# A 16-expert layer joined to the attention before it, latent stages reordered, six unread products

### What is the reference?

```python
x = x + jnp.tanh(g_xattn[2]) * _L2_xattn_ref(_layernorm(x), ctx_1024, ...)   # 16 heads, rotary
x = x + jnp.tanh(g_ffn[2]) * _L2_ffn_ref(_layernorm(x), ...)
x = x + jnp.tanh(g_xattn[3]) * _L3_xattn_ref(ctx_1024, _layernorm(x), mask, ...)
x = x + jnp.tanh(g_ffn[3]) * _L3_ffn_ref(_layernorm(x), ...)

def _L2_ffn_ref(x, gate_w, w1, w3, w2, sw1, sw3, sw2):      # 16 experts, top 4, and a shared one
    probs = softmax(xf @ gate_w.T)
    top_w, top_idx = top_k(probs, 4)
    combine = zeros(T, 16).at[rows, top_idx].set(top_w / sum(top_w))
    act = silu(einsum('td,ehd->teh', xf, w1)) * einsum('td,ehd->teh', xf, w3)
    moe_out = einsum('ted,te->td', einsum('teh,edh->ted', act, w2), combine)
    return moe_out + silu(xf @ sw1.T) * (xf @ sw3.T) @ sw2.T

def _L3_xattn_ref(x, latents, mask, ...):                   # latents = layernorm(x) of the stream
    q = ln @ W_q                                            # 2 heads of 64
    k, v = split(concatenate([xn @ W_kv, ln @ W_kv], axis=1))
    qn, kn = rmsnorm(q, q_gamma) * SCALE, rmsnorm(k, k_gamma)
    attn = softmax(where(full_mask, qn @ kn.T, neg))
    return (attn @ v) @ W_out + b_out

def _L3_ffn_ref(x, fast_b, w_fc, w_proj, u, v, gate):       # ternary weights, 512 hidden
    h = _bitlinear(x, w_fc) + gate * (x @ v.T @ fast_b.T @ u.T)
    r = maximum(h, 0)
    return _bitlinear(r * r, w_proj)
```

### Which lines change?

Layer 5 (the tail) becomes part of layer 2, so that the barrier between them is gone. The first half's stats, normalisation, turn, logits and choice go into steps 9 to 12 of the third attention. `unit_vector` is split in two, other stages move by a few units, and the second half's turn and logits follow the first expert units. In the layer before, some norm and rotary pieces move by one to three steps. In the latent stages the bias rows are written ahead into a bank of their own (`OUT_BANK`), the values come after the last down product, the second half's turn comes ahead of the up products and its scores ahead of the down products, which are split in two. `idle_products_tensor` puts two products that nobody reads behind the first half's output products and four behind the second half's.

```diff
-        LAYERS = (0, 1, 2, 5)
+        LAYERS = (0, 1, 2)
@@ attend_tensor
+                if A.rope and s == 10:
+                    pe.wait_ge(a_v, 2 * TILES)
+                    four_turn(pe, F_NORM, h_half(0), 5)
+                elif A.rope and s == 11:
+                    logits_tensor(pe, 0)
@@ attend_vector
+                if A.rope and s == 9:
+                    v.wait_ge(a_x, TILES + FOUR)
+                    four_stats(v, o, F_NORM, x_half(0))
+                elif A.rope and s == 10:
+                    four_normalise(v, F_NORM, x_half(0), h_half(0))
+                elif A.rope and s == 12:
+                    choose_four_vector(v, o, 0)
@@ attend_pool
-                    if i == 2:
+                    if i == 1:
+                        rope_pool(gp, 2, KT, 1, rope_k, 3)
                         half_power(gp, 1)
+                    elif i == 2:
+                        gp.wait_ge(normed, 4 * TILES)
@@ tail_vector
-            for h in range(2):
-                four_stats(v, o, F_NORM + h, x_half(h))
-            for h in range(2):
-                four_normalise(v, F_NORM + h, x_half(h), h_half(h))
-            choose_four_vector(v, o, 0)
+            v.wait_ge(a_x, 2 * TILES)
+            four_stats(v, o, F_NORM + 1, x_half(1))
             for r in range(UNITS):
-                unit_vector(v, r)
+                gate_vector(v, r)
                 if r == 0:
+                    four_normalise(v, F_NORM + 1, x_half(1), h_half(1))
+                elif r == 10:
+                    four_normalise(v, L_NORM, x_half(0), latent_half(0))
+                elif r == 11:
+                    weights_vector(v, o, 3)
+                elif r == 12:
+                    latent_squares_vector(v, o, 0, (0, 1))
+                share_vector(v, r)
...
+            latent_in_vector(v, o, 1)
             latent_out_vector(v, o, 0)
-            latent_in_vector(v, o, 1)
             four_normalise(v, L_NORM + 1, x_half(1), latent_half(1))
             latent_end_vector(v, o, 0)
+            latent_squares_vector(v, o, 1, range(4))
+            latent_lengths_vector(v, o, 1)
             four_normalise(v, B_NORM, x_half(0), h_half(0))
-            latent_lengths_vector(v, o, 1)
+            latent_scale_vector(v, o, 1)
             square_vector(v, 0, range(2))
-            latent_scale_vector(v, o, 1)
+            latent_scores_vector(v, o, 1)
             square_vector(v, 0, range(2, CHUNKS))
-            latent_scores_vector(v, o, 1)
+            latent_out_vector(v, o, 1)
             final_vector(v, 0)
-            latent_out_vector(v, o, 1)
@@ tail_tensor
+        def idle_products_tensor(pe, k, n):
+            for _ in range(n):
+                pe.matmul(bank[k][:, :], ident, W("e_q", 0, HALF), start=True, stop=True)
...
-            four_turn(pe, F_NORM, h_half(0), 5)
-            logits_tensor(pe, 0)
-            four_turn(pe, F_NORM + 1, h_half(1), 6)
+            pe.wait_ge(a_sub, 4 * TILES)
             unit_tensor(pe, 0)
...
             down_tensor(pe, UNITS - 1)
+            latent_values_tensor(pe, 0)
+            latent_bias_tensor(pe, 0)
             latent_out_turn_tensor(pe, 0)
+            latent_end_tensor(pe, 0)
+            idle_products_tensor(pe, 5, 2)
             four_turn(pe, L_NORM + 1, latent_half(1), FREE_BANKS[1][0])
-            latent_end_tensor(pe, 0)
             latent_project_tensor(pe, 1, (0, 1))
             latent_project_tensor(pe, 1, (2, 3))
             pe.wait_ge(f_x, 2)
             four_turn(pe, B_NORM, h_half(0), Y3_BANK[0])
+            latent_turn_tensor(pe, 1)
             up3_tensor(pe, 0)
-            latent_turn_tensor(pe, 1)
-            down3_tensor(pe, 0)
             latent_scores_tensor(pe, 1)
+            down3_tensor(pe, 0, range(2))
             latent_probs_tensor(pe, 1)
             latent_values_tensor(pe, 1)
+            down3_tensor(pe, 0, range(2, CHUNKS))
+            latent_bias_tensor(pe, 1)
             latent_out_turn_tensor(pe, 1)
             latent_end_tensor(pe, 1)
+            idle_products_tensor(pe, 5, 4)
             four_turn(pe, B_NORM + 1, h_half(1), Y3_BANK[1])
             up3_tensor(pe, 1)
-            down3_tensor(pe, 1)
+            down3_tensor(pe, 1, range(CHUNKS))
```

More of the change, by code:

```diff
@@ L183, in end_layer @@
             eng.wait_ge(layer_end, 5 * (LAYERS.index(k) + 1))
-        first_use = {0: (0,), 1: (1,), 2: (2, 3, 4, 5), 3: (6, 7)}
+        first_use = {0: (0,), 1: (1,), 2: (2, 3, 4, 5, 6, 7)}
         def norm_vector(v, order, src, dst, n, meanwhile=None):
@@ L775, in attend_scalar @@
                     half_turned(a, 1, 7)
+                if A.rope and s == 10:
+                    turned_scalar(a, F_NORM, 0, 5)
                 if A.biased:
@@ L1280, in l1f_vector @@
                                            ALU.mult, ALU.add).then_inc(m_x, 1)
-                if b == 12:
+                if b == 10:
                     v.wait_ge(m_x, 4)
                     half_stats(v, o, 0)
-                elif b == 13:
+                elif b == 11:
                     half_normalise(v, 0)
@@ L1333, in l1f_tensor @@
                     router_tensor(pe, FIRST_BATCH + b, EARLY)
-                if b == 14:
+                if b == 13:
                     half_turn(pe, 0, 5)
@@ L1450, in expert_pool @@
                 router_pool(g, FIRST_BATCH + b)
-                if b == 12:
+                if b == 10:
                     half_power(g, 0)
-                elif b == 16:
-                    rope_pool(g, 2, KT, 1, rope_k, 3)
         rp, rp_b = sem("rp"), sem("rp_b")
@@ L1553, in build @@
         W1_BANK, W3_BANK, CREP_BANK, ACC_BANK = 0, (1, 2), 3, 4
+        LOGIT_BANK = (2, 7)
         FREE_BANKS = ((5, 6, 7), (1, 2, 3))
-        UP3_BANK, Y3_BANK = (5, 6, 7, 0), (4, 1)
+        UP3_BANK, Y3_BANK, OUT_BANK = (5, 6, 7, 0), (4, 1), 0
         F_NORM, C_NORM, L_NORM, B_NORM = 0, 2, 4, 6
@@ L1664, in choose_four_vector @@
             v.wait_ge(f_logits, h + 1)
-            o.link(v.tensor_copy(lt, bank[7][:, 0:FOUR * FE].rearrange("p (t e) -> p t e", t=FOUR)))
+            o.link(v.tensor_copy(lt, bank[LOGIT_BANK[h]][:, 0:FOUR * FE].rearrange("p (t e) -> p t e", t=FOUR)))
             for t in range(FOUR):
@@ L1691, in logits_tensor @@
             pe.wait_ge(ht_ready, 9 + h)
-            if h == 1:
-                pe.wait_ge(f_sub, 1)
             for i in range(FOUR):
-                ins = pe.matmul(bank[7][:, FE * i:FE * (i + 1)], ht(FOUR * h + i), W("f_gate"), start=True, stop=True)
+                ins = pe.matmul(bank[LOGIT_BANK[h]][:, FE * i:FE * (i + 1)], ht(FOUR * h + i), W("f_gate"), start=True, stop=True)
             ins.then_inc(f_logits, 1)
@@ L1716, in unit_tensor @@
                 .then_inc(f_h1, 1)
+            if r == 1:
+                pe.wait_ge(f_sub, 1)
             if r >= 2:
@@ L1750, in unit_scalar, with gate_vector, share_vector @@
             a.activation(silu[r % 2], bank[W1_BANK][:, :], ACT.Silu).then_inc(f_silu, 1)
-        def unit_vector(v, r):
-            h, e = divmod(r, PAIRS)
+        def gate_vector(v, r):
             v.wait_ge(f_silu, r + 1)
             v.wait_ge(f_h3, r + 1)
+            shared = r % PAIRS == PAIRS - 1
+            if shared and r >= 3:
+                v.wait_ge(f_down, r - 2)
+            v.tensor_tensor(act_t[r % 3] if shared else gated[r % 2], bank[W3_BANK[r % 2]][:, :], silu[r % 2], ALU.mult)\
+                .then_inc(f_gated, 1)
+        def share_vector(v, r):
+            h, e = divmod(r, PAIRS)
+            if e == PAIRS - 1:
+                return
             if r >= 3:
                 v.wait_ge(f_down, r - 2)
[L1758 to L1764, removed]
+            v.wait_ge(f_gated, r + 1)
+            v.wait_ge(f_crep, (PAIRS - 1) * h + e + 1)
+            v.tensor_tensor(act_t[r % 3], bank[CREP_BANK][:, :], gated[r % 2], ALU.mult).then_inc(f_act, 1)
         def latent_mask_vector(v, o):
@@ L1778, in latent_in_vector, with latent_squares_vector @@
             four_stats(v, o, L_NORM + h, x_half(h))
-        def latent_lengths_vector(v, o, h):
+        def latent_squares_vector(v, o, h, pairs):
             at = 24 * h
[L1782 to L1785, removed]
+            if pairs[0] == 0:
+                v.wait_ge(l_qq, h + 1)
+                o.link(v.tensor_tensor(sqq, half_cols(qq, h), half_cols(qq, h), ALU.mult))
+                o.mark(v.tensor_reduce(ss[:, at:at + 8], sqq.rearrange("p (g d) -> p g d", d=L_DIM), AX.X, ALU.add))
+            for i in pairs:
                 x = kk[:, 2 * P * (4 * h + i):2 * P * (4 * h + i + 1)]
@@ L1791, in latent_lengths_vector @@
                                        AX.X, ALU.add))
+        def latent_lengths_vector(v, o, h):
+            at = 24 * h
             o.settle()
@@ L1830, in latent_end_vector @@
             v.wait_ge(l_y, h + 1)
-            add_to_x(v, 6, h, bank[FREE_BANKS[h][2]][:, :]).then_inc(l_x, 1)
+            add_to_x(v, 6, h, bank[OUT_BANK][:, :]).then_inc(l_x, 1)
```

(78 more changed lines are left out.)

3 lines of the change are left out of this document (removed).

### Where does the old version spend its time?

How to read it: one execution, slowest core, us unless ns; L and a number is a source line. 1 busy time by engine, 2 the same in 40 slices (tenths; PEclk the granted TensorE clock), 3 DMA queues, 4 the chain that set the end, 5 groups by cost and what they waited for, 6 DMA issues and landing times.

```text
span 516.7 us, 11094 instructions
## 1 busy us (share of the span) xinstructions
PE 415.5 (80%) x4310; PEld 280.1 (54%) x4310; DVE 369.1 (71%) x1107; ACT 217.1 (42%) x483; POOL 178.3 (35%) x181
## 2 busy tenths in 40 slices
PE   3565688779798798789999678699499998779766
PEld 1433566455465356566676556356356565556544
DVE  5656895279984669788888987889769786537532
ACT  0174761254534365355554331366254225514502
POOL 4200663422311338648669536741211000000000
PEclk9876799689988899989999979899879999968958
DMA  8800000000000000000000000000100000000000
GB/s 329 345 0 0 3 1 1 1 1 3 3 1 1 1 2 1 3 2 3 1 3 3 2 3 1 1 1 3 42 1 1 1 1 1 0 2 0 8 14 20
DMA packets 5063, 10.44 MB, mean 20 GB/s; under 512 B 530, under 2 KB 3730, under 8 KB 4628
## 3 DMA queue, kind: packets, MB, share of 16 engines
q1 hardware_dynamic: 5012, 9.74, 4.9%
HBM read 9.21 MB, written 0.52 MB: 19 GB/s over the span
## 4 chain that ended last, share of the span: by engine, by line
PE 44%; DVE 24%; ACT 7%; issue 5%; POOL 2%; POOLq 0%; DVEq 0%; ACTq 0%
PE bank L1152 4%; DVE rowmax L803 4%; DVE probs L807 3%; PE bank L1719 3%; PE bank L1715 3%; PE bank L1742 3%; PE bank L1368 2%; PE bank L1388 2%; PE bank L650 2%; PE bank L1322 2%; PE bank L1149 2%; DVE bank L802 2%; DVE inverse L824 2%; PE bank L1849 2%; ACT KBD L1165 1%
## 5 line engine op out<-in xcount | busy, mean ns | idle before, releaser
L1152 PE MATMUL bank<-HT,pack 128*128 128x256 f32 x128 | 40.9, 431 | 9.1 <-ACT KBD L1165 7.0
L1201 POOL TENSOR_TENSOR scratch<-scratch,probs 128x512 f32<-128x512 f32 x28 | 35.4, 1274 | 15.8 <-ACT scratch L1174 15.8
L1152 PEld LDWEIGHTS bank<-HT,pack 128*128 128x128 f32 x128 | 21.7, 202 | 18.9 <-ACT KBD L1165 12.1
L773 ACT ACTIVATE probs<-probs 128x512 f32<-128x512 f32 x32 | 20.2, 631 | 27.8 <-DVE probs L807 27.8
L1633 POOL TENSOR_SCALAR var_eps<-mean_var 128x4 f32<-128x4 f32 x6 | 1.4, 229 | 76.0 <-DVE mean_var L1623 76.0
L1244 DVE TENSOR_REDUCE rowmax<-bank 128x8 f32<-128x512 f32 x32 | 21.8, 681 | 6.6 <-PE bank L1322 6.4
L535 PE MATMUL bank<-pack,scratch 128*128 128x128 f32 x128 | 19.6, 301 | 8.3 <-POOL scratch L598 8.3
L1271 DVE TENSOR_TENSOR probsT<-bank,probs 128x512 f32<-128x512 f32 x32 | 20.5, 682 | 7.9 <-PE bank L1368 7.9
L1435 POOL TENSOR_TENSOR KT<-KT,KBD 128x512 f32<-128x512 f32 x16 | 16.7, 1044 | 27.2 <-DVE KBD L1260 27.0
L1411 ACT COPY probsT<-bank 128x512 f32<-128x512 f32 x32 | 18.8, 588 | 16.1 <-PE bank L1348 16.0
L803 DVE TENSOR_REDUCE rowmax<-bank 128x8 f32<-128x512 f32 x32 | 22.0, 687 | 3.7 <-PE bank L650 3.1
(11 more groups left out here) (361 smaller groups left out, 1144.0 us busy)
## 6 DMA issues: line engine op xcount, KB each, us to landing
pack<-in_pack SPq DMA_DIRECT2D x1, 2048.0 KB, 10.6
pack<-in_pack SPq DMA_DIRECT2D x1, 1736.0 KB, 15.1
pack<-in_pack SPq DMA_DIRECT2D x1, 1163.5 KB, 17.7
pack<-in_pack SPq DMA_DIRECT2D x1, 576.5 KB, 5.1
X<-in_x SPq DMA_DIRECT2D x1, 512.0 KB, 4.2
ctxT<-in_ctxt SPq DMA_DIRECT2D x1, 512.0 KB
pack<-in_pack SPq DMA_DIRECT2D x1, 512.0 KB, 11.4
QT<-in_ctx SPq DMA_DIRECT2D x1, 512.0 KB
```

What stands on the lines that cost most here:

```text
L773: a.activation(PB[:, at:at + HALF], PB[:, at:at + HALF], ACT.Exp).then_inc(a_exp, 1)
L1152: ins = pe.matmul(out[:, 0:2 * P], W("e_k" if kind == "K" else "e_q", P * i, P), HT[:, 2 * P * q:2 * P * q + 2 * P], start=True, stop=True)
L1201: g.tensor_tensor(qx[:, q % 2, i].rearrange("p b (s k) -> p b s k", s=2), qs[q_count(n) % 2].rearrange("p (b k) -> p b k", b=4)[:, :, None ...
```

### What were the times without the change?

| | before |
|---|---|
| time, median of 3 | 517.39 us |
| the profiled execution's own time | 518.47 us |
| its span in the profile | 516.7 us |
| mean granted TensorE clock | 0.901 of full |
| TensorE matmul busy | 415.5 us (80%) |
| VectorE busy | 369.1 us (71%) |
| ScalarE busy | 217.1 us (42%) |
| GpSimd busy | 178.3 us (35%) |
| chain that ended last | PE 44%, DVE 24%, ACT 7%, issue 5% |

### What was expected?

Not engine throughput but TensorE running dry at the layer change and a chain of small latent steps, much at half clock, bound the kernel. 7 + 2 - 1.5 + 4 + 2 + 4 + 3 - 1 = 19.5 us gave 498 us, range 490 to 508.

### What happened to the run time?

The edit saved 2.6% of the run time.

| | before | after |
|---|---|---|
| time, median | 518.49 us (4 runs) | 504.69 us (4 runs, 504.64 to 506.51) |
| ratio to before, with 95% interval | | 0.9741 (0.9702 to 0.9779) |
| the profiled execution's own time | 518.47 us | 504.67 us |
| its span in the profile | 516.7 us | 502.9 us |
| mean granted TensorE clock | 0.901 | 0.929 |

The kernel became 13.8 us faster, 2.6%. The busy times hardly move, so the gain is idle time and half clock, not work. The head of the page of the changed kernel: engines' busy time, then shares in 40 slices.

A forecast was written before the change was run, and what follows sets the result against it.

The forecast's parts named there:

- the border's gain: Change of layer: barrier removed and first half's work prepared under the attention; 7 + 2 us gained, 1.5 us lost.
- the effect of the last four unread products: Latent stages' end: idle products mostly fill waits; if they hold the clock, up products (5.21 us) run up to twice as fast.
- The gain in the latent stages: Latent stages: 4 us from the gap before the projections, 4 us pace, 3 us order, less 1 us for idle products.
- running dry: Change of layer: TensorE has no work from its last attention product (368.94 us) to the first expert product (377.69 us).
- 7 + 2 less 1.5: Border: expert products start 7 us earlier, two units escape half clock (2 us), added VectorE work lengthens the attention's end 1.5 us.
- the 2 us for the clock behind it: Behind the border: two units of the expert products escape the half clock, another 2 us.
- the first half's value products: Latent stages: values and the last expert product swap places, 2 us gained.
- The step that failed: Latent stages: bias rows and output products leave the 3.9 us between the second half's turn and its projections, 4 us gained.
- The charge for the unread products: Latent stages: the six idle products mostly fill waits; charged 1 us.
- Pace: Latent stages: projections and, if idle products hold the clock, last up products go at up to twice the pace, 4 us together.
- The new order of scores, down products and bias rows: Latent stages: down products move behind the scores, the second half's bias rows leave its chain; 3 us gained.
- The way to a slower kernel: Idle products at half clock on the chain (11 us), attention steps delayed, experts' start gives nothing; near 523 us, slower 0.03.

### Why was the prediction right in direction and too large in size?

The forecast was 498 us, a gain of 19.5 us; measured were 504.7 us and 13.8 us. The time lies inside the range of 490 to 508 us. The direction, the size of the border's gain and the effect of the last four unread products held. The gain in the latent stages did not.

**The main cause of the measured outcome is the border between the attention and the expert layer.** There used to be 8.75 us between the last attention product (368.94 us) and the first expert product (377.69 us): 3.85 us of waiting, then the turns and logits of the expert layer at half clock, and the experts started at half clock too. The prediction called all of it running dry; it was waiting and small serial work. Now the first expert product follows 0.30 us behind the last attention product, at full clock. With the whole border put back and all else as changed the kernel took 511.4 us instead of 504.7: 6.7 of the 13.8 us (7.6 us by the ratios to the kernel before). In the stretch from the last attention product to the addition of the expert sum the border is worth 8.6 us (85.3 against 76.7); 4.3 of them are the barrier itself, as the kernel with only the barrier put back showed (81.0 us), the other 4.3 the norm, turn, logits and choice done under the attention's last steps. The prediction had 7 + 2 less 1.5, that is 7.5 us net, for this; measured are 8.6 less the 1.4 to 1.55 us by which the added VectorE steps lengthen the attention's end, about 7.1 us. The two parts were sized less well than their sum: the first product starts 8.8 us earlier behind the attention (0.30 against 9.11 us), not 7, and nothing is left of the 2 us for the clock behind it, since from the first expert product to the addition it took 76.4 us with the change and 76.2 us with the border put back. That the second half's norm and turn, now between the units, use up what the clock gives back is argued, not shown.

**The new order of the expert units gave another 3.0 us** (from the last attention product to the addition 88.2 us before, 85.3 with the border put back and the rest as changed). Part of it is argued from the rows, not isolated: the first half's value products, 2.00 us before, now come behind the last down products, which the prediction had put at 2 us.

**The step that failed** is that bias rows and output products leave the time between the second half's turn and its projections, worth 4 us, with nothing said of where they go. They did leave: from the turn's start to the projections it took 1.52 us instead of 5.18, a gain of 3.7 us, of which 0.6 is pace (the turn took 0.65 us instead of 1.24). But the output products went to a place ahead of the turn, together with two unread products, and the turn waited for both while its input was ready: it started 10.15 us behind the addition of the expert sum instead of 3.88, a loss of 6.3 us. TensorE takes its instructions in order, so work taken out of one gap of a chain has to be looked for in the gap before. The time from the addition to the projections went from 9.1 to 11.7 us instead of down to 5. With the unread pair away it was 8.5 to 8.7 us, and with the turn also back ahead of the output products 6.85 us and the kernel at 500.7 us, 0.9682 of the kernel before (0.9616 to 0.9748). So the best order that was run gains 2.2 us here, about the 2.07 us that the bias rows took in the gap, and not 4. The Trainium skill, "TensorE: Matmul & The Clock Gate", section "What happens when you issue a matmul", says that on TensorE the weight loads can be pulled ahead but the matmuls stay in program order; the turn at 455.91 us, whose input was complete at 450.44, agrees.

**The charge for the unread products** (1 us, "mostly fill waits") was near in sum and wrong in kind. The first pair stood on the chain and cost 3.0 to 3.2 us up to the projections (11.7 against 8.5 and 8.7). The last four filled a wait of 4 us down to 0.55 us and bring 2.4 to 2.8 us: without them the up products took 6.06 and 6.44 us, with them 3.70. Without all six the kernel took 505.6 us, within the scatter of the 504.7 with them.

**The terms for pace and order.** Pace was given 4 us: the projections went from 6.61 us (466.23 to the end of their last records) to 4.88 and the last up products from 5.21 to 3.70, 3.2 us together. The new order of scores, down products and bias rows was given 3 us: from the projections' end to the second half's output products it took 23.5 us before and 22.8 after, 0.8 us. There the normalisation that feeds the last layer's first half now comes behind the lengths on VectorE, and TensorE stood idle for 2.27 us before that turn (464.59 us); this link is read from the trace and was not tested.

In sum, behind the addition of the expert sum: 2.6 us lost ahead of the projections, 2.5 gained from there to the second half's output products, 2.5 gained from there to the end, 2.4 us net, where the prediction's terms for the latent stages (4 + 4 + 3 - 1) made 10. The border and the expert units gave 11.5 us from the last attention product on, where its terms for them made 11 (7 + 2 + 2).

**The way to a slower kernel** (523 us, a figure given without its sum) was that the unread products run at half clock on the chain and that the attention's steps are delayed by the work put between them. Both happened, but small: 3.62 us of half clock in the first pair, and 1.4 us at the attention's end, where the same output product came 1.27 us earlier than before at 359.96 us and 0.11 us later at 369.05. So the 1.4 us are hidden by a lead of 1.27 us for which the prediction had no term; that it cancels them is luck. The rows show where it arises: before, TensorE waited 1.17 us for VectorE ahead of the attention's third score products (335.93 us), and in the changed kernel it does not (334.66 us). Norm and rotary pieces ahead of that place were moved, but which of them does it is open, since no run isolated it.

### What carries over to other kernels?

When stages of one chain are reordered for an in-order engine, write down for each gap what now stands ahead of the instruction that the chain needs next; a product that leaves one gap lands in another. Unread products paid where the engine would wait anyway and something sizeable followed (2.4 us here, for 3.6 us of products in a 4 us wait), and cost nearly their full length where the next input was already there (3.0 to 3.2 us for 3.62 us of products at half clock). At this border between layers, half of the 8.6 us was the barrier and half the place of the small serial work behind it (4.3 us each). Taking the barrier away without moving that work was not run.

### What did the runs show of the hardware?

The clock fell without a long gap. In the changed kernel TensorE was busy for 3.40 us of the 4 from 446 to 450, its idle times there were at most 0.7 us, and yet the output products at 450.63 ran at half clock. Each row gives the length, the busy time of TensorE, its weight loads, VectorE, ScalarE and GpSimd (instructions in brackets), the granted clock, the DMA share and GB/s:

```profile
446.00:450.00 4.00, 3.40 (x34) 1.56 (x30) 3.79 (x20) 0.01 (x1) 1.20 (x2) 0.90 0.02 6
450.00:454.00 4.00, 3.37 (x10) 2.55 (x11) 1.66 (x6) 0.57 (x1) 0.00 (x0) 0.50 0.00 0
```

With the border put back, the same instructions with much the same pauses kept full clock: from 453 to 457 us, as far behind the addition as 446 to 450 in the changed kernel, TensorE was busy for 3.17 us and the clock stood at 1.00. The windows from 454 us on and the output and unread products:

```profile
454.00:458.00 4.00, 2.70 (x10) 1.10 (x10) 3.27 (x19) 0.59 (x1) 1.20 (x2) 1.00 0.02 6
458.00:462.00 4.00, 3.13 (x20) 1.89 (x20) 2.00 (x9) 0.78 (x1) 1.08 (x2) 1.00 0.00 0
```

```profile
457.48 1.16 PE L1933 MATMUL bank<-pack,KBD 128*128 128x128 f32 x8 [0.68 <-ACT KBD L1990]
458.47 1.88 PE L2155 MATMUL bank<-pack 128*128 128x512 f32 x4
```

So the same two unread products took 3.62 us in one kernel and 1.88 in the other. The output products ran at half clock in each of the five traces in which no barrier stands ahead of the experts (1.91 to 2.08 us) and at full clock in the two in which one does (1.16 us), 80 to 90 us behind the barrier. From the addition on the programs of the changed kernel and of these two are the same; the traces show that the stage lies elsewhere in time, and no run shows why the clock differs.

Waits of 3.85 us (the border before), 3.40 us (the barrier alone put back) and 3.98 us (ahead of the last turn, without the four unread products) were each followed by products at half clock. Not every wait of about that length was: in the changed kernel four records of 256 columns ran at full clock, in 1.10 us, behind a wait of 3.41 us at 51.45 us, and in the kernel without unread products two such records did, in 0.70 us, behind a wait of 3.58 us at 220.48 us. The Trainium skill, "TensorE: Matmul & The Clock Gate", section "Why this matters for your kernels", advises against long idle times between bursts of products because the clock falls back to its lower level. The traces agree at the border and ahead of the last turn; the two waits named last did not cost the clock, and the fall between 446 and 454 us is one that this advice alone does not foresee.
